# Three more PSUM banks for the early score strips, the last keys loaded in three pieces, and new program positions

### What does this kernel compute?

```python
x = L0_attn_u
sa, ca, ga, sb, cb, gb = modulation(L0_c, L0_wmod)     # per batch entry
h = _layernorm(x) * (1 + ca) + sa
x = x + ga * state_space(h)          # projections, causal conv, chunks of 32, gated layernorm, out_proj
h = _layernorm(x) * (1 + cb) + sb
# _L0_ffn_ref(h):
scores = einsum('bqhd,bkhd->bhqk', q, k) * scale       # q, k, v from rmsnorm(h)
out = einsum('bhqk,bkhd->bqhd', softmax(scores), v) @ wo.T
h1 = h + out
ffn = h1 + moe(rmsnorm(h1))          # top 2 of 8 experts, silu(x w1) * (x w3) w2
x = x + gb * ffn
```

### Which lines change?

It does four things. The early strips from the 20th on, and the first strips over the last keys, may also use banks 2, 3 and 6, once the tiles have released them; attention waits for those strips before it takes the banks over. The last pair's keys are loaded in three pieces (head pairs 0-1, 2-3, 4-7), each with a semaphore of its own, ahead of the last query part's store and the query load; queries and keys have separate semaphores, and a unit's first late strip waits for its own piece. The three q/k stores keep their order otherwise. Most position numbers of leads, tiles, tails, early strips and of the steps beside the attention are new.

```diff
-EARLY_RUNS = ((112.9, 3), (116.0, 11), (120.8, 2), (124.7, 3), (127.0, 5), (137.3, 3), (137.8, 3), (145.0, 2),
-              (146.1, 2), (156.1, 2), (161.4, 9), (199.4, 3))
+EARLY_RUNS = ((119.6, 3), (121.1, 11), (123.0, 2), (125.4, 3), (126.7, 5), (137.5, 3), (139.1, 3), (140.9, 2),
+              (144.1, 2), (151.8, 2), (168.7, 9), (189.9, 3))
+OF_TILES = (2, 3, 6)
+LAST_KEYS = (slice(0, 2), slice(2, 4), slice(4, 8))
-    LEAD_AT = (-6.3, 31.4, 64.4, 95.7)
-    TILE_AT = (-2.5, 15.3, 32.4, 46.7, 64.1, 79.4, 96.3, 111.6)
-    TAIL_AT = (0.1, 32.5, 63.8, 96.0)
+    LEAD_AT = (-6.7, 31.4, 64.4, 95.7)
+    TILE_AT = (-2.7, 15.8, 32.0, 47.0, 64.5, 78.6, 96.3, 110.5)
+    TAIL_AT = (0.1, 32.5, 63.4, 96.2)
-    TAIL_USES = ({"g": 29.0, "out": 32.3, "n2": 47.8, "qv": 50.0}, {"k": 51.0})
+    TAIL_USES = ({"g": 29.7, "out": 31.8, "n2": 45.8, "qv": 51.6}, {"k": 51.6})
...
         def load_qk(v):
-            sp.wait_ge(qk_stored, 16 * 2 * PARTS * (v + 1))
+            sp.wait_ge(k_stored, 16 * PARTS * (v + 1))
...
-            sp.dma_start(keep["q"][:, :, of_q], q_pairs[:, :, of_q]).then_inc(qk_loaded[v], 16)
-            sp.dma_start(keep["k"][:, :, of_k], k_pairs[:, :, of_k]).then_inc(qk_loaded[v], 16)
+            if v < NS - 1:
+                sp.dma_start(keep["k"][:, :, of_k], k_pairs[:, :, of_k]).then_inc(k_loaded[v], 16)
+            else:
+                for pairs, landed in zip(LAST_KEYS, last_k_loaded):
+                    sp.dma_start(keep["k"][:, pairs, of_k], k_pairs[:, pairs, of_k]).then_inc(landed, 16)
+                store_q(v, PARTS - 1)
+            sp.wait_ge(q_stored, 16 * PARTS * (v + 1))
+            sp.dma_start(keep["q"][:, :, of_q], q_pairs[:, :, of_q]).then_inc(q_loaded[v], 16)
...
-            tails=[(25.8, mean_of_y), (27.7, gate_y), (37.9, add_output), (38.5, gate_h2), (41.0, shift_h2),
-                   (55.3, first_rest), (62.6, second_rest)],
-            tiles=[(-2.7, mix_heads(0)), (0.9, mix_heads(1)), (3.7, decay_y_off), (8.1, add_state), (10.1, add_y)],
+            tails=[(26.0, mean_of_y), (27.4, gate_y), (37.7, add_output), (38.2, gate_h2), (38.4, shift_h2),
+                   (54.9, first_rest), (63.0, second_rest)],
+            tiles=[(1.1, mix_heads(0)), (1.3, mix_heads(1)), (4.7, decay_y_off), (6.4, add_state), (10.1, add_y)],
...
-            tiles=[(-24.4, turn), (-12.6, difference(0)), (-6.3, difference(1)), (-0.5, use_state), (1.4, diagonal(0)),
-                   (2.5, diagonal(1)), (6.4, place_tokens)],
+            tiles=[(-24.4, turn), (-12.5, difference(0)), (-6.3, difference(1)), (-2.0, use_state), (1.0, diagonal(0)),
+                   (3.3, diagonal(1)), (6.4, place_tokens)],
...
-    bank_of, filled_before, last_in = {}, {}, {4: None, 5: None, 7: None}
+    ahead_of_scores = early[19:] + first
+    bank_of, filled_before, last_in = {}, {}, dict.fromkeys((4, 5, 7, *OF_TILES))
     for entry in number:
-        free = [k for k in last_in if k != 7 or entry not in beside_experts]
+        free = [k for k in last_in if (k != 7 or entry not in beside_experts)
+                and (k not in OF_TILES or entry in ahead_of_scores)]
...
-        if n == len(early):
-            pe.wait_ge(ssm["qk_loaded"][3], QK_LOADED)
+        if entry == first_in[bank_of[entry]] and bank_of[entry] in OF_TILES:
+            ssm["banks_read"](pe, (bank_of[entry],))
...
+            if n >= len(early) and entry[2] == first_later(of):
+                if of < len(LAST_KEYS):
+                    pe.wait_ge(ssm["last_k_loaded"][of], 16)
+                elif half_of(of) == 1 and of % QUADS == 0:
+                    for landed in ssm["q_loaded"][2:]:
+                        pe.wait_ge(landed, 16)
```

More of the change, by code:

```diff
@@ L117, in run @@
             part(of)
-    LEAD_USES = ({"xn": -57.1, "bc": -52.1, "cs": -39.4}, {"dt": -56.4, "x": -48.3, "sums": -38.9, "z": -36.4})
-    TAIL_USES = ({"g": 29.0, "out": 32.3, "n2": 47.8, "qv": 50.0}, {"k": 51.0})
+    LEAD_USES = ({"xn": -58.2, "bc": -54.1, "cs": -39.9}, {"dt": -56.5, "x": -51.3, "sums": -39.4, "z": -38.6})
+    TAIL_USES = ({"g": 29.7, "out": 31.8, "n2": 45.8, "qv": 51.6}, {"k": 51.6})
     number = []
@@ L305, in state_space_and_qkv @@
     split_ready = sem("split_ready")
-    qk_stored = sem("qk_stored")
-    qk_loaded = [sem(f"qk_loaded{v}") for v in range(NS)]
+    k_stored = sem("k_stored")
+    q_stored = sem("q_stored")
+    k_loaded = [sem(f"k_loaded{v}") for v in range(NS - 1)]
+    q_loaded = [sem(f"q_loaded{v}") for v in range(NS)]
+    last_k_loaded = [sem(f"last_k_loaded{g}") for g in range(len(LAST_KEYS))]
     pads_stored = sem("pads_stored")
@@ L390, in store_qk, with store_q @@
         def store_qk(v):
-            of_q, of_k = slice(v * P, (v + 1) * P), slice(v * G * P, (v + 1) * G * P)
-            q_part, k_part = qk_part[:, :, 0:P], qk_part[:, :, P:]
+            of_k = slice(v * G * P, (v + 1) * G * P)
+            k_part = qk_part[:, :, P:]
             for ready, part in ((part0_ready, 0), (part1_ready, 1), (split_ready, 2)):
                 sp.wait_ge(ready, v + 1)
-                to, parts = Q_RUNS[part]
-                sp.dma_start(q_stack[:, to, of_q], q_part[:, parts, :]).then_inc(qk_stored, 16)
                 to = K_RUNS[part]
                 sp.dma_start(k_stack[:, to, of_k],
-                             repeat(k_part[:, part, :], to.stop - to.start)).then_inc(qk_stored, 16)
+                             repeat(k_part[:, part, :], to.stop - to.start)).then_inc(k_stored, 16)
+                if v < NS - 1 or part < PARTS - 1:
+                    store_q(v, part)
+        def store_q(v, part):
+            to, parts = Q_RUNS[part]
+            sp.dma_start(q_stack[:, to, v * P:(v + 1) * P], qk_part[:, parts, 0:P]).then_inc(q_stored, 16)
         def load_qk(v):
             of_q, of_k = slice(v * P, (v + 1) * P), slice(v * G * P, (v + 1) * G * P)
-            sp.wait_ge(qk_stored, 16 * 2 * PARTS * (v + 1))
+            sp.wait_ge(k_stored, 16 * PARTS * (v + 1))
             if v == 0:
                 sp.wait_ge(pads_stored, 16 * 2)
-            sp.dma_start(keep["q"][:, :, of_q], q_pairs[:, :, of_q]).then_inc(qk_loaded[v], 16)
-            sp.dma_start(keep["k"][:, :, of_k], k_pairs[:, :, of_k]).then_inc(qk_loaded[v], 16)
+            if v < NS - 1:
[6 more added lines that the diff above has]
+            sp.dma_start(keep["q"][:, :, of_q], q_pairs[:, :, of_q]).then_inc(q_loaded[v], 16)
         run(leads=[(-66.4, build_segments), (-66.3, late_loads)],
@@ L571, in first_part @@
         def first_part(v):
-            wait(act, qk_stored, 16 * 2 * PARTS * v)
+            wait(act, k_stored, 16 * PARTS * v)
+            wait(act, q_stored, 16 * PARTS * v)
             bank_filled(act, 0, "qv", v)
@@ L589, in second_part @@
             nc.scalar.copy(qk_part[:, 1, :], qk_rest[:]).then_inc(part1_ready, 1)
[L591 to L597, removed]
+        run(leads=[(-57.0, modulate), (-31.4, other_rstd), (-50.1, negate_A),
+                   (-48.8, copy_channels(0, "bc", slice(2, 4))), (-51.1, softplus_exp, -52.4),
+                   (-44.5, copy_channels(1, "x", slice(0, 2))), (-38.1, softplus_ln, -49.1), (-36.6, decay, -34.9),
+                   (-28.2, silus)],
+            tails=[(26.5, rstd_of_y), (28.6, scale_y), (33.3, copy_gT), (38.1, rstd_of_x1), (43.9, rms_of_h2),
+                   (47.2, scale_h2), (50.3, copy_n2T), (53.2, first_part), (54.2, copy_v), (58.2, second_part)],
+            tiles=[(-17.4, copy_rows), (-3.5, exponential(0)), (-0.2, exponential(1)), (6.1, copy_y)])
     def gpsimd(pool):
@@ L638, in scale_state @@
                                ALU.mult).then_inc(state_scaled, 1)
-        run(tiles=[(5.5, inputs_of_tile), (5.9, scale_state)])
+        run(tiles=[(5.9, inputs_of_tile), (13.9, scale_state)])
     def vector(dve, early):
@@ L895, in second_rest @@
             V.tensor_tensor(qk_part[:, 2, :], qk_rest[:], qk_part[:, 1, :], ALU.subtract).then_inc(split_ready, 1)
[L897 to L900, removed]
-            tails=[(25.8, mean_of_y), (27.7, gate_y), (37.9, add_output), (38.5, gate_h2), (41.0, shift_h2),
-                   (55.3, first_rest), (62.6, second_rest)],
-            tiles=[(-2.7, mix_heads(0)), (0.9, mix_heads(1)), (3.7, decay_y_off), (8.1, add_state), (10.1, add_y)],
+        run(leads=[(-62.6, normalise_x), (-46.8, other_means), (-71.9, widen_c), (-28.2, copy_gates), (-51.2, dt_raw),
+                   (-47.8, dt_sum, -50.9), (-40.6, dt_last, -47.7), (-33.2, split_sums, -42.5), (-46.8, tap((2, 3), 0)),
+                   (-46.5, tap((2, 3), 1)), (-35.5, tap((2, 3), 2)), (-38.2, tap((0, 1), 0)), (-36.8, tap((0, 1), 1)),
+                   (-36.7, tap((0, 1), 2)), (-17.0, keep_halo), (-13.7, make_gates)],
+            tails=[(26.0, mean_of_y), (27.4, gate_y), (37.7, add_output), (38.2, gate_h2), (38.4, shift_h2),
+                   (54.9, first_rest), (63.0, second_rest)],
```

(43 more changed lines are left out.)

### What did one profiled run look like?

How to read it: one execution, slowest core, us unless ns; L and a number is a source line. 1 busy time by engine, 2 the same in 40 slices (tenths; PEclk the granted TensorE clock), 3 DMA queues, 4 the chain that set the end, 5 groups by cost and what they waited for, 6 DMA issues and landing times.

```text
span 306.8 us, 6563 instructions; the slowest of 8 cores (301.5 to 306.8 us)
## 1 busy us (share of the span) xinstructions
PE 252.2 (82%) x2512; PEld 148.1 (48%) x2512; DVE 232.3 (76%) x573; ACT 163.9 (53%) x293; POOL 60.5 (20%) x88
## 2 busy tenths in 40 slices
PE   1858699597677976878785699999999889999994
PEld 1636556465455552423321333333343335979993
DVE  2697968989888686798896968788789723647644
ACT  4556277178639554211410268888789867365220
POOL 9005148426707668000000000000000000000000
PEclk9995769779899897755555579999999999999999
DMA  5937010000004424103137700000000000000000
GB/s 115 250 82 151 2 13 5 0 13 3 3 5 97 95 79 105 33 26 92 33 89 214 298 0 3 2 1 2 2 2 0 2 2 1 2 0 0 20 0 17
DMA packets 26611, 14.28 MB, mean 47 GB/s; under 512 B 13300, under 2 KB 25204, under 8 KB 26196
## 3 DMA queue, kind: packets, MB, share of 16 engines
q1 hardware_dynamic: 26580, 13.86, 17.3%
HBM read 11.04 MB, written 3.60 MB: 48 GB/s over the span
## 4 chain that ended last, share of the span: by engine, by line
PE 40%; issue 18%; POOL 16%; DVE 14%; DMA 4%; ACT 4%; SPq 2%; DVEq 0%; POOLq 0%; ACTq 0%
PE bank L1404 10%; PE bank L1417 8%; POOL x_pad L620 7%; DVE row_max L1549 7%; PE bank L1342 6%; POOL x_to L630 5%; PE bank L1389 5%; PE bank L1433 4%; DMA k<-k_stack 2%; DMA x_all<-in_u 2%; POOL x_ds L625 2%; POOL x_dt L613 2%; ACT seg_mix L1501 2%; DVE conv L763 1%; SPq L363 1%
## 5 line engine op out<-in xcount | busy, mean ns | idle before, releaser
L1549 DVE TENSOR_REDUCE row_max<-bank 128x1 f32<-128x512 f32 (+1 forms) x128 | 81.0, 685 | 17.3 <-PE bank L1342 17.0
L1501 ACT ACTIVATE seg_mix<-bank 128x1024 f32<-128x1024 f32 x64 | 65.1, 1026 | 34.0 <-PE bank L1389 31.6
L1342 PE MATMUL bank<-k,q 64*128 64x512 bf16 (+1 forms) x160 | 50.8, 426 | 9.1 <-DVE row_max L1549 6.3
L1404 PE MATMUL bank<-seg_mix,v 128*32 128x256 f32 x512 | 41.7, 399 | 2.4 <-ACT o_sb L1466 2.2
L1389 PE MATMUL bank<-q,k 64*128 64x256 bf16 x256 | 36.3, 283 | 0.1
L1342 PEld LDWEIGHTS bank<-k,q 64*128 64x128 bf16 x160 | 12.7, 102 | 48.2 <-DVE row_max L1549 32.1
L763 DVE SCALAR_TENSOR_TENSOR conv<-pre,conv_w,conv 128x256 f32<-128x256 f32 x48 | 24.2, 565 | 0.5 <-ACT conv L469 0.5
L1628 DVE TENSOR_TENSOR seg_rhs<-seg_rhs,bank 128x512 f32<-128x512 f32 x16 | 11.0, 687 | 17.3 <-ACT seg_rhs L1486 16.0
L1486 ACT ACTIVATE seg_rhs<-bank 128x512 f32<-128x512 f32 x16 | 9.6, 597 | 23.5 <-PE bank L1417 23.4
L620 POOL TENSOR_TENSOR x_pad<-rows,dt 32x256 f32<-32x256 f32 x32 | 20.8, 648 | 2.0
L1404 PEld LDWEIGHTS bank<-seg_mix,v 128*32 128x32 f32 x512 | 10.5, 109 | 16.7 <-issue 11.6
(11 more groups left out here) (204 smaller groups left out, 442.7 us busy)
## 6 DMA issues: line engine op xcount, KB each, us to landing
k<-k_stack SPq DMA_DIRECT2D x4, 512.0 KB, 5.6
q<-q_stack SPq DMA_DIRECT2D x4, 256.0 KB, 4.0
x_pad<-in_w_T SPq DMA_DIRECT2D x1, 1024.0 KB, 7.4
xc<-in_w_T SPq DMA_DIRECT2D x1, 1024.0 KB, 10.8
x_to<-in_w_T SPq DMA_DIRECT2D x1, 1024.0 KB, 12.7
seg_rhs<-in_neg_delta SPq DMA_DIRECT2D x4, 192.0 KB
k_stack<-qk_part SPq DMA_DIRECT2D x4, 192.0 KB, 2.2
x_all<-in_u_own SPq DMA_DIRECT2D x1, 512.0 KB, 5.4
```

The lines of the kernel that those rows point to most:

```text
L1342: last = MM(to[:, i * (end - begin):(i + 1) * (end - begin)], q[half_rows(odd), pair, queries(of, slice(t * P, (t + 1) * P))], k[half_rows ...
L1404: last = MM(bank[32 * h:32 * h + 32, 6, 0:COLS], v_pad[:, kt, u % QUADS * HEADS + h, :], probs[:, n % RING, slot_of(h), :], start=(kt == 0 ...
L1501: A(probs[:, n % RING, :, :].rearrange("p h s -> p (h s)"), bank[:, 2 * (n % 2):2 * (n % 2) + 2, :].rearrange("p k s -> p (k s)"), ACT.Exp ...
L1549: V.tensor_reduce(row_max[:, of, r, t * HEADS + heads.start:t * HEADS + heads.stop:heads.step], frm.rearrange("p (h s) -> p h s", h=len(he ...
```

### How fast was the old version?

| what | value |
| --- | --- |
| median of 3 runs | 308.55 us (308.14 to 309.59) |
| the profiled execution | 308.59 us, span 306.8 us (core 6, the slowest) |
| spans of the 8 cores | 301.5 to 306.8 us |
| 120 to 145 us | TensorE busy 20.97, VectorE 20.06, ScalarE 4.48, granted clock 0.57 |
| 145 to 159 us | TensorE 10.30, VectorE 12.43, ScalarE 4.30, clock 0.50 |
| 159 to 166 us | TensorE 4.19, VectorE 4.88, ScalarE 0.00, clock 0.50 |
| 166 to 172 us | TensorE 4.06, VectorE 5.42, ScalarE 0.00, clock 0.50 |
| 172 to 250 us (attention) | TensorE 73.71, VectorE 62.07, ScalarE 61.23, clock 0.94 |
| 250 to 307 us (experts) | TensorE 51.30, VectorE 30.44, ScalarE 25.02, clock 1.00 |

### What happened to the run time?

Faster: a run takes 3.2% less time than it did.

The kernel with the change took 298.3 and 299.0 us, against 308.56 us before (308.14 to 309.59): a ratio of 0.9675, 95% interval 0.963 to 0.972. That is 10 us faster. The forecast was 305.3 us, with a range of 301.8 to 308.6. Two more executions of it, of 303.1 and 306.8 us, are left out of the ratio as slow ones: in the second all four cores of one die were granted a lower clock and took 303.5 to 305.1 us, in the first only core 0 stood out (301.3 us).

A forecast was written before the change was run, and what follows sets the result against it. Between 120 us and 172 us VectorE was taken to set the pace, so any gain is its idle time removed: 2.40 + 0.91 + 0.6 - 0.7 = 3.2 us, giving 305.3 us, range 301.8 to 308.6.

The forecast's parts named there:

- The other new positions: New positions other than the early strips beside the last tile: mostly keep each engine's order within a tile; zero, uncertainty 1.5 us.
- The terms of the stretch: Between 120 us and 172 us: VectorE idle time removed, less 0.7 us more idle beside the last tile; 3.2 us in all.
- The keys: Before the last keys: loaded in three pieces, the first quarter lands about 3 us sooner, winning VectorE's 2.40 us idle.
- The banks: Six banks let TensorE put strips down without waiting for VectorE, so the 0.91 us idle for the output projection goes.
- The early strips behind the last tile: Strips after the last tile's token placement on TensorE leave VectorE less to fill its waits: 0.7 us more idle.
- The clock: Half speed over much of 120 to 172 us; may widen the gain if TensorE's gaps close; no size given.

### Why was the prediction wrong?

It said that VectorE sets the pace between 120 us and the start of attention, that any gain there is idle time taken from it, and that the gain would be 3.2 us, to 305.3 us. The kernel became 10 us faster (ratio 0.9675). The direction and the reading of that stretch held; one whole term of the sum was set to zero and was not zero.

**The main cause, measured.** The gain has two nearly equal halves. Banks and key pieces alone, with every old position, took 303.7 us against 308.9 us, ratio 0.9834: 5.1 us. New positions alone, without banks and pieces, took 303.5 us, ratio 0.9858: 4.4 us. Together 9.5 of the 10 us. The intervals are wide (0.9766 to 0.9903 and 0.977 to 0.9946). The median span of the eight cores (the median core, below) leaves out what befalls one core alone, and scatters by 0.5 us over 19 executions of the kernel before where the time scatters by 1.2: by it the whole change wins 7.4 us (303.4 to 296.1), banks and pieces 3.5 and the new positions 3.3 us.

**The step that failed.** "The other new positions mostly keep each engine's order within a tile; I put them at zero, with an uncertainty of 1.5 us." With only the positions of leads, tiles, tails, attention and expert steps new, and the early strips in their old places, the kernel was 3.9 us faster (ratio 0.9872, interval 0.9816 to 0.9928). The argument looked inside a tile, where the order indeed mostly stays. But the lists interleave leads, tiles and tails of different pairs, and there the order changed: VectorE mixed the first heads of the first tile after ten of the second lead's twelve conv taps and now does so after all twelve; in later pairs the head mixing stood ahead of the lead's step-size sums and is now behind them; and on TensorE half of a lead's channel projections came behind a tile's state products and now all come ahead of them. VectorE was busy for 74.3 of the 85.6 us from 20 us to the end of the sixth tile, so what holds it up there shows in the time. All five kernels with the new order of leads and tiles (the whole change, and it without the banks, without the pieces, without both, and without both and with the strips in old places) were through six tiles (the start of the addition that completes y of the sixth) at 103.4 us on the median core, the three with the old order (the kernel before, and it with only the strips moved and with only banks and pieces) at 105.9 us: 2.5 us. Behind the first row maximum another 0.8 us went, in attention. No run tells which of these moves matters most.

What within those 2.5 us is idle time and what is shorter work can be read, though no run isolates it. Up to the sixth tile VectorE does the same 225 instructions in both orders. On the median core it was busy with them for 85.5 to 85.9 us in the three kernels with the old order and 84.1 to 84.4 us in the five with the new; its idle time was 20.1 to 21.9 and 18.5 to 19.5 us. So about half of it is that the same work took less time, and the rows point to GpSimd. Two rows of the kernel before, core 4, VectorE, show what that costs: the same pair of instructions while GpSimd works, and after its last one.

```profile
69.79 1.77 DVE L880 SCALAR_TENSOR_TENSOR h_all<-h_all,rstd,gate_rows 128x128 f32<-128x128 f32 x2 [0.46 <-ACT rstd L540]
...
142.93 0.61 DVE L880 SCALAR_TENSOR_TENSOR h_all<-h_all,rstd,gate_rows 128x128 f32<-128x128 f32 x2
```

GpSimd on the same core in the first of these stretches:

```profile
66.11 2.73 POOL L620 TENSOR_TENSOR x_pad<-rows,dt 32x256 f32<-32x256 f32 x4
68.92 0.63 POOL L625 TENSOR_TENSOR x_ds<-x_dt,decays 128x256 f32<-128x256 f32 x1
69.51 1.89 POOL L630 TENSOR_TENSOR x_to<-x_dt,decays 32x256 f32<-32x256 f32 x3
```

1.77 us against 0.61 us for two. Up to the sixth tile, the VectorE instructions that overlap one of GpSimd's took 15.0 us longer in all than the shortest of their form would have, and all the others together 0.6 us longer (kernel before, median core). With the new order the 15.0 us are 12.6 to 13.1 in the five kernels, in the three with the old order 13.9 to 15.0. So the order also decides how much of VectorE's work is held up beside GpSimd's, and that is 1.5 us here on average. The Trainium skill, "SBUF — State Buffer", section "Who interferes with whom", states that a VectorE instruction with two SBUF inputs contends with a GpSimd instruction that reads SBUF; these rows agree.

The idle half may in part be TensorE's clock, which differs from core to core: in the kernel before, core 1 was granted 0.825 of full speed on average up to the sixth tile and reached it at 107.2 us, core 3 0.870 and 104.9 us. Over all cores the mean is 0.86 with the old order and 0.87 with the new. A straight line through all 64 cores, with the clock as one term and the order as the other, leaves 2.3 us to the order, an estimate.

**The terms of the stretch, sized at 3.2 us in all.** VectorE's idle time at the four places that the sum named, medians of the eight cores in the profiled executions:

| place | before | after | won | forecast |
| --- | --- | --- | --- | --- |
| from the seventh tile to the output addition | 3.2 | 2.7 | 0.5 | -0.7 |
| before the output addition | 0.9 | 0.0 | 0.9 | 0.91 |
| around the key projection | 1.6 | 0.7 | 0.9 | 0.6 |
| before the last keys | 2.0 | 0.0 | 2.0 | 2.40 |

That is 4.3 us, and the stretch from the sixth tile to the first row maximum became 4.3 us shorter (60.0 to 55.7).

**The keys, sized at 2.40 us.** The mechanism was right: in one piece the load took 6.21 us, the first of three pieces lands in 2.3 us, and the idle time is gone. The 2.40 us was the slowest core's. Putting the single piece back into the whole change, with the query load and the last query store ahead of it again, cost 3.6 us of time, 1.7 us on the median core.

**The banks, sized at 0.91 us for the output projection and 0.6 us for the key projection.** Putting three banks back into the whole change cost 2.5 us. The 0.91 us was exact. The other part was undersized, and credited to the wrong thing, to there being no strips before that projection. That is the strips' order; with the new order and three banks VectorE idles 2.1 us there, 1.79 of it for ScalarE's copy of the key projection. With the old order and six banks it is 1.4 us, with both 0.7. Only the two together win the 0.9 us.

**The early strips behind the last tile, sized at 0.7 us of loss.** Right in sign by themselves: with only the strips moved VectorE idled 3.7 instead of 3.2 us there, and the kernel took 1.0048 times as long (1.0017 to 1.008), 1.5 us more. Not all of the 1.5 us comes from this place: in the profiled execution that kernel was already 0.9 us late at the sixth tile, up to which the two programs are the same. With the new lead and tile order this loss can't be seen: new positions with and without the strips moved, 0.9858 and 0.9872, agree within their intervals.

**The clock, named as what might widen the gain.** It may have, in part. Before, core 6, the slowest, was granted half speed (1.2 GHz) from 120 to 126 us, while it did the last tile, and again from 130 to 181 us, well into attention. Windows of core 6 before: stretch, length, busy us of TensorE, its weight loads, VectorE, ScalarE and GpSimd with instruction counts, then the granted clock (1.00 is 2.4 GHz), DMA share, GB/s.

```profile
120.00:123.00 3.00, 2.99 (x14) 1.29 (x15) 0.51 (x1) 0.42 (x2) 1.52 (x2) 0.50 0.01 2
123.00:126.00 3.00, 3.00 (x61) 2.15 (x62) 2.72 (x6) 0.43 (x2) 0.00 (x0) 0.50 0.01 3
...
130.00:171.00 41.00, 29.79 (x127) 10.61 (x127) 35.70 (x76) 6.80 (x21) 0.00 (x0) 0.50 0.36 105
171.00:176.00 5.00, 3.88 (x29) 2.08 (x28) 4.68 (x13) 1.96 (x2) 0.00 (x0) 0.50 0.71 297
176.00:181.00 5.00, 5.00 (x44) 1.64 (x39) 3.60 (x11) 2.38 (x3) 0.00 (x0) 0.51 0.00 0
```

Two of these windows on core 4 before, which spans 304.4 us, and then core 1 after, its slowest:

```profile
120.00:123.00 3.00, 3.00 (x76) 1.74 (x74) 1.85 (x4) 0.74 (x2) 0.62 (x1) 0.80 0.01 3
123.00:126.00 3.00, 2.03 (x19) 0.59 (x7) 2.97 (x8) 1.03 (x4) 0.00 (x0) 1.00 0.12 26
```

```profile
120.00:123.00 3.00, 2.95 (x107) 2.14 (x107) 1.93 (x7) 1.77 (x5) 0.37 (x1) 1.00 0.03 8
123.00:126.00 3.00, 1.35 (x4) 0.28 (x3) 2.96 (x7) 0.51 (x1) 0.00 (x0) 1.00 0.51 142
...
130.00:171.00 41.00, 32.03 (x142) 11.97 (x142) 38.44 (x84) 9.95 (x24) 0.00 (x0) 0.54 0.42 133
171.00:176.00 5.00, 5.00 (x67) 2.04 (x63) 4.20 (x12) 3.84 (x5) 0.00 (x0) 0.96 0.07 28
176.00:181.00 5.00, 4.84 (x59) 2.01 (x59) 4.22 (x11) 4.16 (x6) 0.00 (x0) 1.00 0.01 2
```

Core 6 was 2.1 us behind core 4 when the seventh tile was done (117.8 and 115.7 us) and 3.3 us behind at the last tile's state addition (134.5 and 131.2 us). In attention the clock's return counts too. Core 1 before had full speed back by 171 us:

```profile
171.00:176.00 5.00, 3.94 (x51) 1.88 (x52) 4.66 (x15) 3.70 (x4) 0.00 (x0) 1.00 0.16 62
```

It took 135.7 us from the first row maximum to the end, core 4, at 0.50 in the same window, 138.7 us. After the change all eight cores took 136.5 to 136.8 us.

**The slowest core.** The median core's gain is 7.4 us, the time's is 10. The rest is that after the change the slowest core stands 0.8 and 0.9 us behind the median core in the two executions that the ratio rests on, and in the kernel before 2.7 us on average of 19. This is the weakest part of the 10 us. An execution of 303.1 us that the ratio leaves out has core 0 4.6 us behind its median core, and with it the changed kernel's average is 2.1 us. So this part may be chance.

### What carries over to other kernels?

Where every engine runs a hand-ordered list, the order across stages is a cost term of its own and not noise: compare the interleaving of neighbouring stages on the busiest engine before calling new positions worthless. In a program on eight cores, read the median of the cores beside the slowest one. A strip of work that fills gaps needs enough buffers that the filler never holds up the step behind it; here three more banks were worth about 2.5 us with no work removed. And a transfer that opens the next stage is worth cutting so that only its first part stands ahead of the first consumer; here that took away a wait of 1.1 to 2.5 us, by core.

### What did the runs show of the hardware that was not expected?

VectorE instructions stretched more than anticipated beside GpSimd: a pair of 128x128 multiply-adds took 1.77 us instead of 0.61 us, and all such stretching together came to 15.0 us of the 105.6 us up to the sixth tile, on the median core.

The granted clock differed between cores that run the same program: in one execution of the kernel before, core 6 was at half speed from 120 to 126 us, while core 4 had 0.80 and 1.00 in those two windows, and core 6 lost a further 1.2 us on core 4 in that tile. On core 6 it stayed at half speed from 130 to 171 us, while TensorE was busy for 29.8 of the 41 us. After the change it was busy for 32.0 of these 41 us on core 1, at a mean clock of 0.54.
